# Edge loop of a graph network: products kept in SBUF, gates used twice instead of squared, and a new order of TensorE's work

**Profile.** How to read it: one execution, slowest core, us unless ns; L and a number is a source line. 1 busy time by engine, 2 the same in 40 slices (tenths; PEclk the granted TensorE clock), 3 DMA queues, 4 the chain that set the end, 5 groups by cost and what they waited for, 6 DMA issues and landing times.

```text
span 1053.3 us, 13701 instructions
## 1 busy us (share of the span) xinstructions
PE 958.4 (91%) x3958; PEld 543.7 (52%) x3958; DVE 807.3 (77%) x1535; ACT 311.1 (30%) x448; POOL 575.3 (55%) x578
## 2 busy tenths in 40 slices
PE   2979998998999989999999948999999999999995
PEld 2854543444443434434444428666676666656663
DVE  5677899899899898998398777227778667774498
ACT  3423342433433323323121242232322322222341
POOL 7075777777776777764000000477777777771022
PEclk9988999999999999989999966899999999999998
DMA  9466877777776776865210100100100010010002
GB/s 205 139 190 193 237 239 231 234 237 228 238 238 207 233 247 210 251 193 156 80 40 0 3 20 4 14 6 6 46 5 6 5 45 6 5 6 2 1 25 73
DMA packets 121535, 118.61 MB, mean 113 GB/s; under 512 B 41726, under 2 KB 108938, under 8 KB 121482
## 3 DMA queue, kind: packets, MB, share of 16 engines
q1 hardware_dynamic: 98698, 72.42, 23.4%
q0 software_dynamic: 22784, 45.57, 16.3%
HBM read 112.47 MB, written 5.46 MB: 112 GB/s over the span
## 4 chain that ended last, share of the span: by engine, by line
PE 54%; DVE 22%; issue 9%; POOL 7%; DMA 3%; ACT 3%; DVEq 2%; SPq 0%; POOLq 0%
PE psum L831 11%; PE psum L950 8%; PE psum L960 7%; PE psum L818 6%; DVE psum L1382 3%; PE psum L841 3%; DVE x_rows L1820 3%; POOL high L661 3%; POOL high L663 3%; PE psum L929 3%; DVE high L1386 2%; PE psum L864 2%; PE psum L871 2%; PE psum L938 2%; DVE high L1390 2%
## 5 line engine op out<-in xcount | busy, mean ns | idle before, releaser
L625 POOL DMA_INDIRECT high<-xn_rows,srci x336 | 321.2, 956 | 126.5 <-issue 108.4
L831 PE MATMUL psum<-high 128*64 128x512 f32 x672 | 196.5, 641 | 1.4 <-DVE high L1390 1.4
L1109 ACT ACTIVATE high<-high 128x1024 f32<-128x1024 f32 x96 | 91.2, 950 | 245.1 <-DVE high L1386 245.1
L960 PE MATMUL psum<-high 128*125 128x256 f32 x640 | 143.3, 379 | 0.0
L950 PE MATMUL psum<-xT,high 128*128 (+1 forms) x320 | 141.9, 591 | 0.0
L818 PE MATMUL psum<-filter_weights,shared 54*128 54x256 f32 x672 | 113.0, 420 | 25.9 <-DVE high L1390 25.9
L960 PEld LDWEIGHTS psum<-high 128*125 128x125 f32 x640 | 120.0, 187 | 22.4 <-issue 3.7
L661 POOL DMA_INDIRECT high<-source_rows,high x104 | 109.4, 1052 | 38.6 <-issue 31.3
L663 POOL DMA_INDIRECT high<-dest_rows,high x104 | 107.7, 1036 | 33.2 <-issue 31.1
L818 PEld LDWEIGHTS psum<-filter_weights,shared 54*128 54x128 f32 x672 | 68.2, 194 | 107.4 <-issue 55.9
L1382 DVE TENSOR_TENSOR psum<-psum,high 128x1024 f32<-128x1024 f32 x96 | 104.8, 1092 | 12.1 <-PE psum L818 10.2
(11 more groups left out here) (273 smaller groups left out, 1245.5 us busy)
## 6 DMA issues: line engine op xcount, KB each, us to landing
high<-in_ea SPq DMA_DIRECT2D x48, 896.0 KB, 6.0
shared<-in_ea SPq DMA_DIRECT2D x96, 108.0 KB
high<-xn_rows,srci POOLq DMA_INDIRECT x336
high<-in_w SPq DMA_DIRECT2D x8, 512.0 KB, 4.9
x_rows<-in_x SPq DMA_DIRECT2D x5, 448.0 KB
xn_rows<-low SPq DMA_DIRECT2D x5, 448.0 KB
out_rows<-x_rows SPq DMA_DIRECT2D x5, 448.0 KB
high<-source_rows,high POOLq DMA_INDIRECT x104, 2.4
```

The costliest lines, as they stand in the source:

```text
L625: pool.indirect_dma_start(gath[j % DEPTH][:, t, :], None, xn_rows_d, bass.IndirectOffsetOnAxis(ap=srci[:, j, t:t + 1], axis=0)).then_inc(s ...
L831: ins = pe.matmul(bank[j % 2][g, :], sel[j % 2][:, t, :], msgs[j % DEPTH][:, t, :], start=(t < 2), stop=(t >= CT - 2), skip_group_check=True)
L960: ins = pe.matmul(bank[4 + b // 2][0:NB, C * (b % 2):C * (b % 2) + C], hid[:, k, NB * b:NB * b + NB], W2s[e % 2][:, k, :], start=(k == 0 a ...
L1109: act.activation(gate[c % DEPTH][:, ts, :], gate[c % DEPTH][:, ts, :], ACT.Square).then_inc(gates_squared, 1)
```

**Timings so far.**

| | us |
|---|---|
| median of 3 runs | 1056.54 (1050.93 to 1059.3) |
| the profiled execution | 1055.09 |
| its span in the profile | 1053.3 |
| TensorE busy | 958.4 (91%) |
| VectorE busy | 807.3 (77%) |
| GpSimd busy | 575.3 (55%) |
| ScalarE busy | 311.1 (30%) |

**Task.**

```python
xn = _layernorm(x, axis=-1)
# edge_attr_54: feature1, edge_attr_256: gate_edge
f1 = feature1 @ w_f1a @ w_f1b * gate_edge
h1 = segment_sum(xn[src] * f1, dst, num_segments=N)
f2 = f1 * gate_edge
h2 = segment_sum(xn[src] * f2, dst, num_segments=N)
# then dense layers on h1 and h2, and a normalisation over all nodes
```

**Patch.** VectorE writes the product of the filter result and the gathered row back over the gathered row in SBUF, for both parts of the chunk first; the first message is that product times the gate, and the second message is the first message times the gate again, so ScalarE squares no gates. The filter products of the next chunk wait for that first product (`sources_filtered`). TensorE's order in a chunk is now: both filter parts of the next chunk, the turn of the last window, the side job, then both parts of the window sums. The parts are the even and the odd tiles. SyncE's loop is written out; features come in one transfer of 64 rows for each of two partition groups (the last two chunks in two transfers), and source indices for two chunks at a time. All semaphores of the loop count two per chunk.

```diff
@@ -51,8 +51,13 @@
 DEPTH = 3
 KV = 4
 FT = 4
-IDX = 6
+
+IDXG = 2
+IDX = 3 * IDXG
 AHEAD = 2
+
+TILES = (range(0, CT, 2), range(1, CT, 2))
+HALVES = (slice(0, CT, 2), slice(1, CT, 2))
 MIXER = 8 * NC
 FOLDS = 5
 BY_POOL = 3
...
@@ -501,32 +505,35 @@
                     sp.wait_ge(rows_normalised, BW * (g + 1 - BY_POOL))
                 for b in ROWS:
                     sp.dma_start(xn_v[b, BW * g:BW * g + BW, :], rows_n[b, BW * g:BW * g + BW, :]).then_inc(rows_stored, 16)
-            for j in range(AHEAD):
-                sp.dma_start(srci[:, j, :], src[j]).then_inc(indices_loaded[j], 16)
+            def indices(g):
+                sp.dma_start(srci[:, IDXG * (g % 3):IDXG * (g % 3) + IDXG, :],
+                             src[IDXG * g:IDXG * g + IDXG].rearrange("c p t -> p c t")).then_inc(indices_loaded[g % 3], 16)
+
+            indices(0)
             sp.wait_ge(window_bases_ready, 1)
             npass = sp.value_load(celli[0:1, 0:1], min_val=1, max_val=N // WIN + 1)
 
             with sp.Fori(0, npass) as p:
-                with sp.Fori(0, NCH // IDX) as i:
-                    for j in range(IDX):
-                        q = p * NCH + i * IDX + j
-                        c = i * IDX + j
-
-                        sp.wait_ge(filters_multiplied, q * 2 + 2)
-
-                        ft = ea54[bass.ds(c, 1)].rearrange("o f t p -> (o f) t p")
-                        for r, first, part in ((0, 0, slice(0, 2)), (64, 1, slice(1, 3))):
-                            sp.dma_start(feat[j % 2][r:r + 54].rearrange("f (a b) p -> f a (b p)", b=2),
-                                         ft[:, first:first + 6, :].rearrange("f (a b) p -> f a b p", b=3)[:, :, part, :]
-                                         .rearrange("f a b p -> f a (b p)")).then_inc(features_loaded[j % 2], 16)
-
-                        sp.wait_ge(messages_summed, q * 2 + 2)
-
-                        a = (j + AHEAD) % IDX
-                        sp.dma_start(srci[:, a, :], src[bass.ds(c + AHEAD, 1)].rearrange("o p t -> (o p) t")
-                                     ).then_inc(indices_loaded[a], 16)
-                        sp.dma_start(gate[j % DEPTH], ea256[bass.ds(c, 1)].rearrange("o p (t c) -> (o p) t c", t=CT)
-                                     ).then_inc(gate_loaded[j % DEPTH], 16)
+                for c in range(NCH):
+
+                    sp.wait_ge(filters_multiplied, p * (2 * NCH) + (2 * c + 2))
+
+
+                    if c < NCH - 2:
+                        sp.dma_start(fraw[:, FT * P * (c % 2):FT * P * (c % 2) + FT * P],
+                                     bass.AP(ea54.tensor, 54 * CT * P * c, [[3 * P, 2], [CT * P, 64], [1, FT * P]])
+                                     ).then_inc(features_loaded[c % 2], 16)
+                    else:
+                        for r in range(2):
+                            sp.dma_start(feat[c % 2][64 * r:64 * r + 54], ea54[c][:, 3 * r:3 * r + FT, :]
+                                         ).then_inc(features_loaded[c % 2], 16)
+
+                    sp.wait_ge(messages_summed, p * (2 * NCH) + (2 * c + 2))
+                    if c % IDXG == 0:
+
+                        indices((c // IDXG + 1) % (NCH // IDXG))
+                    sp.dma_start(gate[c % DEPTH], ea256[c].rearrange("p (t c) -> p t c", t=CT)
+                                 ).then_inc(gate_loaded[c % DEPTH], 16)
 
             sp.wait_ge(messages_summed, npass * (2 * NCH) + 2 * DEPTH)
             sp.dma_start(esrc, edges[0].rearrange("(p c) -> p c", p=P)).then_inc(second_edges_loaded, 16)
...
@@ -616,8 +623,9 @@
                 with pool.Fori(0, NCH // IDX) as i:
                     for j in range(IDX):
 
-                        pool.wait_ge(indices_loaded[j], (p * (NCH // IDX) + i) * 16 + 16)
-                        for h, tiles in enumerate((range(0, 4), range(4, CT))):
+                        if j % IDXG == 0:
+                            pool.wait_ge(indices_loaded[j // IDXG], (p * (NCH // IDX) + i) * 16 + 16)
+                        for h, tiles in enumerate(TILES):
 
                             pool.wait_ge(messages_summed, p * (2 * NCH) + i * (2 * IDX) + (2 * j + h + 1))
                             pool.sem_inc(waits_passed, 1)
...
@@ -806,54 +814,54 @@
             pe.wait_ge(window_bases_ready, 1)
             npass = pe.value_load(celli[0:1, 0:1], min_val=1, max_val=N // WIN + 1)
 
-            def filters(q, use, j, h):
+            def filters(p, c, h):
 
                 if h == 0:
-                    pe.wait_ge(features_loaded[j % 2], use * 32 + 32)
-
-                pe.wait_ge(messages_ready, q * 2 + (h + 1))
-                for t, r, slot in (((0, 0, 0), (2, 64, 0), (1, 0, 1), (3, 64, 1)),
-                                   ((4, 0, 3), (5, 64, 2), (6, 64, 3)))[h]:
-                    s = t + h
+
+                    pe.wait_ge(features_loaded[c % 2], p * (8 * NCH + 16) + (c // 2 * 16 + (16 if c < NCH - 2 else 32)))
+
+                pe.wait_ge(sources_filtered, p * (2 * NCH) + (2 * c + h + 3))
+                for t, r in (((0, 0), (4, 64), (2, 0), (6, 64)),
+                             ((1, 0), (3, 64), (5, 64)))[h]:
+                    s = (t // 2, t // 2 + 5)[h]
                     ins = pe.matmul(bank[2 + s // 2][:, C * (s % 2):C * (s % 2) + C],
-                                    feat[j % 2][r:r + 54, slot, :], wf[r:r + 54, :], start=True, stop=True)
+                                    feat[c % 2][r:r + 54, t if r == 0 else t - 3, :], wf[r:r + 54, :], start=True, stop=True)
                 ins.then_inc(filters_multiplied, 1)
 
-            def sums(q, j, h):
+            def sums(p, j, h):
 
 
                 if h == 0:
-                    pe.wait_ge(window_copied, q + 1)
-                    pe.wait_ge(windows_selected, q + 1)
-                pe.wait_ge(messages_ready, q * 2 + (h + 3))
-                for t in (range(0, 4), range(4, CT))[h]:
-                    g = slice(WIN * (t % 2), WIN * (t % 2) + WIN)
+                    pe.wait_ge(window_copied, p * (2 * NCH) + (2 * j + 3))
+                    pe.wait_ge(windows_selected, p * (2 * NCH) + (2 * j + 3))
+                pe.wait_ge(messages_ready, p * (2 * NCH) + (2 * j + h + 3))
+                for i, t in enumerate(TILES[h]):
+                    g = slice(WIN * (i % 2), WIN * (i % 2) + WIN)
                     ins = pe.matmul(bank[j % 2][g, :], sel[j % 2][:, t, :], msgs[j % DEPTH][:, t, :],
-                                    start=(t < 2), stop=(t >= CT - 2), skip_group_check=True)
+                                    start=(h == 0 and i < 2), stop=(h == 1 and i >= 1), skip_group_check=True)
                 ins.then_inc(messages_summed, 1)
 
-            def turn_window(v, w):
-
-
-                pe.wait_ge(window_copied, v + 3)
-                pe.wait_ge(window_added, v + 2)
+            def turn_window(p, w):
+                pe.wait_ge(window_copied, p * (2 * NCH) + (2 * w + 7))
+                pe.wait_ge(window_added, p * (2 * NCH) + (2 * w + 7))
                 for f in range(4):
                     ins = pe.matmul(bank[6][:, WIN * f:WIN * f + WIN], wsum[w % 2][:, P * f:P * f + P], both[:, :],
                                     start=True, stop=True)
-                ins.then_inc(window_transposed, 1)
+                ins.then_inc(window_transposed, 2)
 
             with pe.Fori(0, npass) as p:
                 for h in range(2):
-                    filters(p * NCH, p * (NCH // 2), 0, h)
+                    filters(p, 0, h)
                 for c in range(NCH):
+                    if c + 1 < NCH:
+                        for h in range(2):
+                            filters(p, c + 1, h)
+                    if c:
+                        turn_window(p, c - 1)
+                    job(p, c)
                     for h in range(2):
-                        if c + 1 < NCH:
-                            filters(p * NCH + (c + 1), p * (NCH // 2) + (c + 1) // 2, c + 1, h)
-                        sums(p * NCH + c, c, h)
-                    if c:
-                        turn_window(p * NWIN + (c - 1), c - 1)
-                    job(p, c)
-                turn_window(p * NWIN + (NCH - 1), NCH - 1)
+                        sums(p, c, h)
+                turn_window(p, NCH - 1)
 
 
             with pe.Fori(0, NC) as n:
...
@@ -1023,11 +1031,15 @@
         def _(act):
 
             act.sem_inc(messages_ready, 2)
+            act.sem_inc(sources_filtered, 4)
             act.sem_inc(filters_multiplied, 4)
             act.sem_inc(messages_summed, 2 * DEPTH)
-            act.sem_inc(window_copied, 2)
-            act.sem_inc(window_added, 2)
-            act.sem_inc(window_transposed, 2)
+
+            act.sem_inc(window_copied, 5)
+            act.sem_inc(window_added, 7)
+            act.sem_inc(window_transposed, 7)
+            act.sem_inc(windows_selected, 1)
+            act.sem_inc(first_messages_ready, 4)
             act.sem_inc(outer_summed, 2)
             act.sem_inc(counts_summed, 2)
```

(57 more changed lines are left out.)

**After the run.** The kernel now needs 9.1% more time.

The changed kernel takes 1150.6 us (median of 10 runs, 1145.15 to 1155.08) against 1054.64 us before: a ratio of 1.0911, 95% interval 1.0878 to 1.0943. The range of the forecast ended at 1058.

What follows compares the result with a forecast made beforehand. GpSimd's gathers were taken to bound the edge loop, limiting VectorE's possible 16 us gain to about 9.6, taken as 9: 1056.5 - 9 = 1047.5, rounded to 1048 us, range 1040 to 1058.

Steps and rivals of the forecast that it cites:

- remove nothing that VectorE waits for: Edge loop, SyncE: larger feature transfers and fewer SyncE waits were claimed to take away no VectorE waiting, so no gain.
- buys no VectorE time: Edge loop, VectorE products: 1208 ns for 1024 elements with a PSUM operand, 1200 ns for 1000 elements of SBUF.
- a gather at 0.95 us: Edge loop, GpSimd: each gather 0.95 us of work plus 0.30 us to the next, seven a chunk.
- the limit that would stop any gain: Edge loop, GpSimd: gathers need 8.75 us a chunk, 420 us in all, stopping VectorE's 16 us gain at about 9.6.
- The 9 us that the forecast took from GpSimd's waiting: Edge loop, GpSimd: of 18.1 us waiting for window sums, 9.6 us could be won back; 9 taken.
- The waits that the change was to remove: Edge loop, VectorE: 9.7 us for filter products and 4.3 + 1.9 us for squared gates, about 16 us.
- The strongest way to the other side: Edge loop: later window sums free gather buffers late, GpSimd waits 0.3 us more a chunk, about 1070 us; slower, chance 0.12.

**Why the prediction was wrong.**

**Main cause.** The change was forecast to take 1048 us, about 9 us less; it took 1150.6, 96 us more. The feature transfer of a chunk, written with a leading dimension of two, runs as about two streams of packets: in 455 us of the loop one or two are under way for 324 us, three or more for 10. Its 128 packets of 2,048 bytes take 7.5 to 10.8 us of each chunk. The gates landed in 14.7 us instead of 6.0: in a burst that was counted, 792 of their packets pass beside the features and 93 only behind them. The loop took one such round per chunk, about 11.2 us instead of 9.1 (537.4 and 437.4 us over 48 chunks). The kernel before, given nothing but feature transfers with this leading dimension (and SyncE's loop written out for them, which costs nothing in a run of 1054.19 us told below), took 1154.65 us against 1056.1. The changed kernel with the same bytes in two transfers of 64 rows took 1115.09 us, and with one transfer of 128 rows 1114.81 us.

**The step that failed.** The prediction said that larger feature transfers and fewer waits of SyncE "remove nothing that VectorE waits for". That looked only at what could be gained. No feature or gate wait stood in the profile before, so the transfer was entered in the sum as zero, and its new shape was not priced. A transfer that nobody waits for has slack, and the rows before gave it: what its engines move in a chunk had to fit into the period of the loop, 437.4 us over 48 chunks or 9.1 us. In the new shape the features alone took 7.5 to 10.8 us of two streams, and the share of the gates came on top. TensorE waited 67.8 us for features and VectorE 82.7 us for gates, where the forecast had nothing for either.

**The second cause, hidden behind the first.** That moving the products out of PSUM "buys no VectorE time" was right: 1207 to 1221 ns for 1024 elements after, 1208 to 1225 before. What was missed is what it costs GpSimd: the forecast kept a gather at 0.95 us. While VectorE multiplies two operands that both lie in SBUF, a gather that GpSimd prepares takes 1.40 us on the mean, and 0.95 beside other work (the changed kernel with the features in two transfers). The Trainium skill (SBUF — State Buffer, section "Who interferes with whom") says that a VectorE instruction with two SBUF inputs contends with a GpSimd instruction that reads SBUF; these gathers, which read their indices from SBUF, agree with it. The same section tells of a probe in which such a product did not stall a transfer, and infers that preparing one needs only the write side; here the preparing of a gather is held up, by 0.45 us. With the products in SBUF as the only change, the kernel took 1092.58 us (ratio 1.0367), and the gathers 1.13 us. The changed kernel with the features in two transfers and messages of one SBUF operand, which leaves the products out of the messages and shortens these operations to about 0.7 us, took 1054.19 us, where two operands gave 1115.09.

**The losses do not add.** The transfer alone costs 9.5%, the products alone 3.7%, the whole change 9.1%. Each sets a length for the same round of the loop, and the longer one counts: about 11.2 us for the two streams, and in the changed kernel with the features in two transfers 7 x (1.18 + 0.32) = 10.5 us for the gathers. Where the features set the pace, GpSimd has idle time (73.3 us of waiting for window sums) in which its longer gathers cost little; that this hides them is worked out from these figures and not tried by itself.

**What held.** Gathers were named as the limit that would stop any gain: 7 x 1.25 = 8.75 us a chunk. The run with messages of one operand agrees. VectorE was busy 724.9 us there instead of 807.3, and the kernel was no faster than before; GpSimd spent 335.6 us on gathers and 108.6 us between them, and VectorE waited 85.7 us for what they fetched. The 9 us that the forecast took from GpSimd's waiting came out in no run: in this one the waiting fell from 18.1 to 12.8 us, and the gathers took 14.4 us more. The waits that the change was to remove did go: in the changed kernel VectorE waits 1.6 us for filter products (10.2 before, counting both parts) and for no squares.

**The strongest way to the other side** was named as TensorE's new order, by which GpSimd would wait longer for window sums, with 1070 us. The direction came true by another cause. The wait did grow in the changed kernel, from 18.1 to 73.3 us, but in the same order, with the features in two transfers, it was 10.0 us, and with messages of one operand as well 12.8 us.

**What stays open.** The gathers are held up more in the changed order of VectorE (1.18 us on the mean) than with the products alone in the old order (1.13 us), with four such products a chunk in both. In the new order two first messages follow one another without a PSUM operand between them; that this is the reason was not tried. Nor was a variant tried in which the messages of the new order read the product from PSUM, so what the new order costs beside messages of full length is not shown.

**What to carry to other kernels.**

Read the pattern of a transfer from its slowest dimension: merging two transfers into one by putting a two in front made 256 KB that land in 5.0 us with a leading dimension of 128 take about 20 us from issue to landing, and it delayed the gates beside it. A wait of zero in the profile says that a transfer has slack, not that its shape is free; compare the time that its packets will take with the period of the loop. Where GpSimd issues gathers all the time, price an operand's move from PSUM to SBUF on GpSimd's rows as well as on VectorE's.

**What the runs showed of the hardware that was not expected.**

- The feature transfers kept one or two packets under way (324 us, against 10 us with three or more), and to issue one took 4.17 us (median) on SyncE's queue instead of 0.29, so the queue that issues is held up as well.
- A gather on GpSimd was lengthened from 0.95 us to as much as 2.02 us beside VectorE products whose operands both lie in SBUF (the changed kernel with the features in two transfers). With four operations of one SBUF operand in their place, at about 0.7 us each, the mean was 1.00 us: a little held up, but not by that much.
- With the features late, TensorE's mean granted clock over the span fell from 0.954 to 0.891, and to 0.77 between 230 and 280 us of the changed kernel, where TensorE stood waiting for them (0.97 before in the same stretch). Filter products that began there after a wait of 3.75 us took 3.79 us, and those of the next chunk, with no wait just before them, 2.00 us: about the two levels of the clock, 1.2 and 2.4 GHz. In this stretch the lower level came with the waits for features and lasted into the work behind them, which it lengthened.
